# Two of the first weight transfers issued from ScalarE's queue instead of SyncE's

**Profiler page.** The page is one execution under the profiler, slowest core; times in us unless marked ns, Lnnn a source line. Parts: engine busy times, 40 slices in busy tenths (PEclk is TensorE's granted clock), DMA queues, the critical chain, the costliest instruction groups (busy, mean ns, idle before and its releaser), DMA issues.

```text
span 145.3 us, 3087 instructions; the slowest of 8 cores (143.7 to 145.3 us)
## 1 busy us (share of the span) xinstructions
PE 139.2 (96%) x1262; PEld 136.1 (94%) x1262; DVE 115.6 (80%) x213; ACT 85.6 (59%) x146; POOL 16.5 (11%) x36
## 2 busy tenths in 40 slices
PE   7997999999999999999999999999999979999991
PEld 7996999999999999999999999999999969986991
DVE  0438283989789999888399999999979949888874
ACT  4254544968498487851476595346395466985700
POOL 5300000000000000030000002079500010220000
PEclk9999999999999999999999999999999999999999
DMA  7679999999300000007999900071343400000001
GB/s 101 211 208 368 298 351 310 333 322 329 142 2 5 0 0 0 5 0 234 234 311 282 377 9 5 0 246 43 119 174 90 201 0 5 0 0 5 0 5 36
DMA packets 4621, 19.47 MB, mean 134 GB/s; under 512 B 512, under 2 KB 1024, under 8 KB 2816
## 3 DMA queue, kind: packets, MB, share of 16 engines
q1 hardware_dynamic: 4608, 19.28, 41.2%
HBM read 19.15 MB, written 0.13 MB: 133 GB/s over the span
## 4 chain that ended last, share of the span: by engine, by line
PE 83%; DVE 6%; DMA 6%; issue 1%; SPq 1%
PE ps L484 10%; PE ps L478 10%; PE ps L413 10%; PE ps L417 10%; PE ps L421 10%; PE ps L479 10%; DMA ct_raw<-in_ctx_t 6%; PE ps L341 5%; PE ps L353 3%; PE ps L551 3%; PE ps L515 2%; PE ps L365 1%; PE ps L389 1%; PE ps L567 1%; DVE ct_lo L971 1%
## 5 line engine op out<-in xcount | busy, mean ns | idle before, releaser
L478 PE MATMUL ps<-p_hi,cr_hi 128*128 128x264 f32 x120 | 30.7, 287 | 0.0
L479 PE MATMUL ps<-p_hi,cr_lo 128*128 128x264 f32 x120 | 30.4, 284 | 0.0
L479 PEld LDWEIGHTS ps<-p_hi,cr_lo 128*128 128x128 f32 x120 | 22.7, 189 | 0.0
L478 PEld LDWEIGHTS ps<-p_hi,cr_hi 128*128 128x128 f32 x120 | 22.6, 188 | 0.0
L413 PE MATMUL ps<-qp_hi,ct_hi 128*128 128x264 f32 x120 | 19.7, 286 | 0.0
L748 ACT ACTIVATE sc<-ps 128x264 f32<-128x264 f32 x32 | 12.4, 390 | 12.2 <-PE ps L421 10.3
L484 PE MATMUL ps<-p_lo,cr_hi 128*128 128x264 f32 x120 | 19.5, 285 | 0.0
L417 PE MATMUL ps<-qp_hi,ct_lo 128*128 128x264 f32 x120 | 19.5, 284 | 0.0
L421 PE MATMUL ps<-qp_lo,ct_hi 128*128 128x264 f32 x120 | 19.4, 283 | 0.0
L484 PEld LDWEIGHTS ps<-p_lo,cr_hi 128*128 128x128 f32 x120 | 16.6, 189 | 0.0
L417 PEld LDWEIGHTS ps<-qp_hi,ct_lo 128*128 128x128 f32 x120 | 16.5, 188 | 0.0
(11 more groups left out here) (222 smaller groups left out, 247.6 us busy)
## 6 DMA issues: line engine op xcount, KB each, us to landing
cr_raw<-in_ctx_r SPq DMA_DIRECT2D x4, 1024.0 KB, 22.6
ct_raw<-in_ctx_t SPq DMA_DIRECT2D x2, 1024.0 KB, 15.5
wq_sb<-in_wq SPq DMA_DIRECT2D x4, 256.0 KB, 6.9
wkt_sb<-in_wkt SPq DMA_DIRECT2D x4, 256.0 KB, 8.5
ct_raw<-in_ctx_t SPq DMA_DIRECT2D x4, 256.0 KB, 8.6
ct_raw<-in_ctx_t SPq DMA_DIRECT2D x2, 512.0 KB, 11.4
w_q_sb<-in_w_q SPq DMA_DIRECT2D x1, 1024.0 KB, 7.1
w_k_sb<-in_w_k SPq DMA_DIRECT2D x1, 1024.0 KB, 10.7
```

The lines of the kernel that those rows point to most:

```text
L478: pe.matmul(o, cr_hi[:, t, d], hi, start=t == 0, stop=False)
L479: pe.matmul(o, cr_lo[:, t, d], hi, start=False, stop=False)
```

**Old kernel.**

| what | value |
|---|---|
| time, median of 3 runs | 146.18 us (146.08 to 146.49) |
| the profiled execution's own time | 147.11 us |
| span of its slowest core (core 1) | 145.3 us |
| spans of its 8 cores | 143.7 to 145.3 us |
| TensorE, matrix products | 139.2 us busy, 96% of the span |
| VectorE | 115.6 us busy, 80% |
| ScalarE | 85.6 us busy, 59% |
| GpSimd | 16.5 us busy, 11% |
| SyncE's transfers | 4608 packets, 19.28 MB, 41.2% of 16 engines' span |
| chain that ended last, by engine | PE 83%, DVE 6%, DMA 6%, issue 1%, SPq 1% |

**Reference program.**

```python
x = x + xattn(layernorm(x), ctx, ctx, Wq, bq, Wk, bk, Wv, bv, Wo, bo)
x = x + attn(layernorm(x), W_Q, W_K, W_V)
x = x + ffn(x, W_r, W_k, W_v, mu_r, mu_k)

def xattn(q, k, v, ...):          # 16 heads of 32, D = 512
    qh, kh, vh = q @ Wq + bq, k @ Wk + bk, v @ Wv + bv      # by head
    attn = softmax(qh @ kh.T / sqrt(32))
    return (attn @ vh) @ Wo + bo
```

**Patch.** The transfers of query weights 1 and key weights (0, 0) are no longer issued by SyncE. ScalarE issues them, as its first two instructions, ahead of its first wait. Their targets, sizes and semaphores are the same, and the order of all that SyncE still issues is the same.

```diff
@@ SyncE
             query_weights(0)
-            query_weights(1)
-            key_weights(0, 0)
             key_weights(0, 1)
             for i in range(4):
                 context_t(i)
@@ ScalarE
+            act.dma_start(wq_sb[:, 1, :, :], wq[1]).then_inc(in_wq[1], 16)
+            act.dma_start(wkt_sb[:, 0, 0, :], wkt[0, 0]).then_inc(in_wkt[0], 16)
             act.wait_ge(S["eps_set"], 1)
             load_table(ACT.Sqrt)
             deviation(0)
```

**Forecast.** The prediction took one serial start, up to the scores in the slowest core, to bound the kernel. Minus 0.3 to 0.6 us for transfers and plus 0.3 to 0.6 us for delays gave 146.2 us, no change, range 145.4 to 147.0 us.

**Effect.** Slower: a run takes 1.1% more time than it did.

The kernel became slower. Its time is 148.12 us (median of 6 runs, 147.76 to 148.29) against 146.34 us before (146.06 to 147.51); the ratio of the two is 1.0107 with a 95% interval of 1.0068 to 1.0145, which is 1.6 us. Medians in this document are over all runs of a kernel; ratios leave out the runs that fell into a slower state of the chip. The profiled execution after took 148.07 us, an ordinary run; that of before took 147.11 us, 0.8 us more than its median; the late context tile in one core fits that.

The account below looks back on a forecast made before the run.

Parts of the forecast that it names:

- the late context tile in one core: Slowest core's start: first context tile landed at 11.32 us, its cast waited 2.19 us; up to 0.82 us may come back.
- Where it acts: Serial start up to the scores: time taken as the slowest core's start of the scores plus a constant.
- The gain: Start of the scores: context tile issued 0.9 us earlier, fewer waits for weights; minus 0.3 to 0.6 us for transfers.
- The delay of the columns: Kernel start: 256 KB beside the columns' 78 KB and the first query weights delays both by 0.3 to 0.8 us.
- its sum: Whole start: minus 0.3 to 0.6 us for transfers, plus 0.3 to 0.6 us for columns and first query weights: about nothing.

**Why the prediction was wrong.**

The prediction was 146.2 us with no change (145.4 to 147.0); the kernel took 148.12 us, 1.07% more than before (0.68 to 1.45%).

**The cause.** The change starts a 256 KB load on ScalarE's queue in the same moment as SyncE's 78 KB of token columns, on which the whole start of the kernel depends. The columns landed 3.45 us after their issue instead of 2.1 us (medians of 8 cores), so TensorE stood idle for 0.2 to 1.0 us, began with them 0.91 us later, and in seven cores stayed at its slow pace, 333 ns for a weight load instead of 192, until 7.4 to 10.2 us (4.5 to 7.2 us before). Adding only a useless 256 KB load on ScalarE's queue to the kernel before made it slower by 1.18%; the same with 2 KB changed it by 0.26% (-0.11 to 0.64%). Moving the columns behind one 256 KB load on SyncE's own queue, with no second queue at all, gave +1.00%.

**Where it acts: right.** It took the time to be the start of the scores plus a constant. That start moved by 1.54 us on average and the time by 1.6 us; what follows it took 133.3 us before and 133.1 us after.

**The gain: set too large.** It credited 0.3 to 0.6 us for the earlier context tile and the weights. The tile did come earlier: in seven cores of the changed kernel the cast that makes its high part no longer waited for it. But the scores don't wait for the cast when the chain ahead of it is late. TensorE's waits between the columns and the scores, for the tile and for weights, were 0.30 us on average before and 0.18 us after, so 0.12 us came back. And the profiled execution before, in which one core lost 0.82 us to the tile, was 0.8 us slower than the median, as the prediction itself suspected.

**The delay of the columns: right mechanism, too small.** It named the rival bytes and set 0.3 to 0.8 us for the columns and the first weights, a size that it worked out from no row, and put only 0.3 to 0.6 us into its sum; the landing moved by 1.35 us at the median, of which 0.91 us reached TensorE, because that engine was busy with warm-up products up to 3.3 us in any case. This is how the bytes went in the two slowest cores, between 1.5 and 2.5 us (q1 is SyncE's queue). In the kernel before, core 1:

```profile
q1 hardware_dynamic: 155, 0.10, 52.9%
```

After the change, core 3, in the same stretch and then from 2.5 to 3.5 us, where q10 is ScalarE's queue:

```profile
q1 hardware_dynamic: 36, 0.02, 57.9%
...
q10 hardware_dynamic: 82, 0.16, 41.2%
q1 hardware_dynamic: 89, 0.06, 37.5%
```

The packets of the columns moved a microsecond later and mixed with those of the weights. The page "DMA: Bandwidth & Descriptors" of the Trainium skill, section "Issuing engines are not separate DMA queues", says that transfers started by different engines run on the same 16 DMA engines and interleave, and that starting them on several engines saves only the time to initiate them. This case's trace agrees: the rows above show both queues' packets in one microsecond, and what was saved on SyncE was 0.9 us of issue.

**The step that was missing: TensorE's pace.** The sum had no term for what an idle TensorE costs after it resumes, and that cost 0.75 us. The warm-up products ahead of the columns are there to bring it to its fast pace. With the columns late they ended too early, and in seven cores a weight load took 333 ns instead of 192 up to 7.4 to 10.2 us. With two more of them in the changed kernel, and the columns still late (3.2 us after issue at the median), the time fell from 148.12 to 146.82 us (ratios to the kernel before 1.0107 and 1.0044), 0.9 us by the ratios; and with three fewer in the kernel before, a start 0.52 us earlier was lost again in full before the scores. This is the largest single part of the error: 0.63 us of the 1.54 us lie behind the first product on the columns, although the waits there had become 0.12 us shorter, which makes 0.75 us of slower work. The page "TensorE: Matmul & The Clock Gate" of the Trainium skill, "Part 1: The HAM clock gate", describes a gate that lets the array run at 1.2 or 2.4 GHz by how busy it has been recently. The traces agree: with the weights issued once the columns had landed, the granted clock of core 3 fell to 0.50 in the second of two waits of 2.46 and 1.85 us, and weight loads then took 337 ns.

**What isn't settled.** How the engines that move data share themselves between the two queues at the very start. In the slowest core after the change only 36 packets moved from 1.5 to 2.5 us, all of SyncE's queue, before a packet of ScalarE's queue is on record; so the columns were held up already before the rival's data moved. Each of these packets took about 257 ns on average, against 55 ns for the 155 packets in the kernel before (worked out from the shares in the rows above). That 2 KB in as many packets do no such harm shows that the size matters, not how. In one core the loss had another cause: with the columns only 0.3 us late at TensorE and the pace fast by 5 us, the key weights on ScalarE's queue landed at 9.67 us and held up the products on them by 0.65 us. Whether the second queue caused that is open, as in one core of the kernel before such weights landed at 8.80 us, and TensorE waited 0.84 us for them. Nor does anything here show whether a moment exists at which ScalarE could issue these weights with a gain: issued once the columns had landed, they came 2 to 3 us too late and the kernel was 4.3% slower.

**What to carry to other kernels.**

Before a second queue takes over a transfer, ask what small transfer at the head of the first queue the kernel stands on: the saved issue time (0.9 us here) is paid with the landing of that transfer, 1.35 us here. Where TensorE is kept busy with empty products until its data comes, a change of when the data lands needs a change of their number too; an idle time of less than 1 us there was worth as much again behind it. And compare the profiled execution's own time with the median before a wait in it is counted as a gain: the wait that this change was to remove stood in the slowest core of an execution that was 0.8 us slower than the median.

**What the runs showed of the hardware that was not expected.**

- A rival transfer of 2 KB at the same moment left the landing of the columns at 1.9 to 2.7 us after issue, one of 256 KB made it 3.4 to 4.4 us.
- A column of the profile can be blind: the granted clock reads 1.00 in the first microseconds, while a weight load takes 333 ns; in a later stretch where it reads 0.50, the same form takes 337 ns. In a start like this the durations of equal instructions tell the level, not the column.
- The moment of the fast pace varies by 3 us between cores that run the same program: 7.4 to 10.2 us in seven cores after the change. A core with 1.65 us of idle time (256 KB on ScalarE's queue) was fast by 8.5 us, another of the same run with 1.30 us only by 10.5 us.
- The granted clock can fall within one wait. With the weights issued once the columns had landed, it fell to 0.50 in core 5 at 9.4 us, inside a single wait of 2.50 us.
- A stretch in which no packet starts isn't one in which the engines that move data are free. In core 1 before, none starts between 4 and 5 us. But 16 packets that started between 3.3 and 3.7 us took 1.7 to 2.2 us each; the share of 2.23 in the row from 3 to 4 us counts their whole time there. The last two columns are the DMA share and GB/s, in core 1 before and then in core 3 after:

```profile
3.00:4.00 1.00, 1.00 (x7) 1.00 (x6) 0.00 (x0) 0.00 (x0) 1.00 (x2) 1.00 2.23 186
4.00:5.00 1.00, 1.00 (x6) 1.00 (x6) 0.88 (x3) 0.00 (x0) 0.74 (x4) 1.00 0.00 0
```

```profile
4.00:5.00 1.00, 0.57 (x2) 0.58 (x3) 0.00 (x0) 0.00 (x0) 0.55 (x1) 1.00 1.00 383
```

More bytes did move early, 383 GB/s against none in that microsecond, and the kernel was slower: the few that it waited for moved late.
